# Six of sixteen convolution tiles of a hybrid layer projected once, by channels, with the taps behind

## The chip, the cores and the metric

The kernel is one program on the 8 cores of one Trainium2 chip. There is no communication: each core computes 64 of the 512 positions of all 4 sequences. The metric is the device time of the slowest core in microseconds, the median over several runs. Before the change it is 123.75 us (three runs, 123.43 to 123.82).

## The reference, cut to what matters

A layer of four residual blocks works on `x` of 4 x 512 x 128: a Mamba-like block, a mixture of 8 experts, an attention over the 4 sequences, and the experts again. The change is mostly in the first block:

```
h = rms(layernorm(x)) * g_in
z, x, B, C, dt_raw = split(h @ W_in.T)            # 256, 256, 8*64, 8*64, 8
x = silu(conv1d(x, conv_w, 4 taps, causal, per channel) + conv_b)
dt = softplus(mean over a head's 32 channels of (dt_raw @ W_dt.T + b_dt))
logA = -exp(A_log) * dt                           # decay of a position and head
# state of a head: h_t = exp(logA_t) h_(t-1) + B_t x_t^T
y = C_t h_t + D * x_t
out = residual + rms(y * silu(z)) * g_out @ W_out.T
```

The kernel computes for its own 64 positions of each sequence one sum over all positions ahead of them: every earlier position contributes B x^T times its decay up to the own chunk. `W_B` is applied after the sum: it gathers h x^T first.

## The kernel before, in words

**Tiles.** A core has a window of 512 positions of 4 sequences, 16 tiles of 128 rows (position) by 128 model channels. Tiles 0 and 1 hold the first 64 positions of the four sequences, tiles 2 and 3 the own 64, tile 4g to 4g+3 (g = 1 to 3) 128 positions of each of the four sequences. They are normalized (`h`), transposed by TensorE (`turn`) and split into a rounded high and a trailing low half of a faster float type (`hT`, `hP`), as every product with them is made of three matmuls: high x high, high x low, low x high (`product`, L1108).

**Convolution.** Projection and taps are one: `WxT` holds W_x times the tap, for each of 4 taps. A tile is 4 taps x 3 = 12 matmuls of 128x256 into a PSUM bank, rows are positions (`conv_tile`). Tiles go in eight pairs (`PAIRS`). VectorE adds the convolution's bias (`biased`, L757) to a pair, ScalarE applies SiLU (L563), VectorE multiplies by the decay factors (`weighted`, L845), TensorE gathers h^T x into four sums (`gather`, L1178). Own tiles 2 and 3 are pair (2, 3) and have no gather; the last pair's bias comes from a matmul with a bias row (L1113).

**Step sizes.** `step_size` makes two matmuls of 16 columns for a tile, put between the taps of the convolutions 0 to 3. Then VectorE `steps_in`, ScalarE `softplus`, VectorE `log_rates`, the sums over later positions on TensorE (L1265 to L1273), ScalarE Exp (`dec`, L557): all weighting waits for it.

**Own positions.** `A2` (GpSimd, L395) and a matmul with `after_half` give the decay differences, Exp gives `M`, GpSimd masks it (L417). B and C of the own positions are projected (`project`), their products G multiply M (`weigh`). `own_sums` is M times x. D times x is made on GpSimd (`xD`, L421) and added by VectorE (`base`). `state` applies W_B to the scaled sums `Zs`, `Sb` holds the state by blocks, `inter` multiplies it with C. `joined` and `own_part` make y.

**Order.** Each engine has its queue written out by hand, in order; semaphores tie them. Nothing is planned by a program. ScalarE and SP issue the DMAs at the start. `keep_busy` are matmuls whose result is unused, put where TensorE would wait. PSUM has eight banks: turnA, turnB (`pT`), convA to convC (`pX`), stateEven, stateOdd (`pZ`), small (`pS`).

**Attention.** After the first experts: `turn_rows`, 7 matmuls of filler, a bias row of the output, products for k and q (L1472), two of four value products (L1476), lengths and scores with 16 columns each (L1484 to L1495), the other two value products, 20 matmuls of filler (L1186), then the weighted values (L1504).

## Time and profile before

| | us |
|---|---|
| median of the runs | 123.75 |
| the profiled execution | 124.09 |
| its span on the slowest core (core 5) | 122.3 |
| spans of the eight cores | 119.5 to 122.3 |
| TensorE busy | 109.4 (89%) |
| VectorE busy | 76.3 (62%) |
| ScalarE busy | 53.1 (43%) |
| GpSimd busy | 32.8 (27%) |

The profile is one execution on the slowest of the cores. The span runs from its first to its last instruction; the profiled execution's time holds 1.8 us more. PE is TensorE's matmuls, PEld its weight loads, DVE VectorE, ACT ScalarE, POOL GpSimd. Matmuls are pipelined, and a busy TensorE is not one at its peak. The granted clock is 1.00 at 2.4 GHz and 0.50 at 1.2 GHz. The first block takes from 0 to about 69 us, the experts to 85, the attention to 104, the experts again to the end.

### The profile page before, as it was taken

How to read it: one execution, taken by the hardware profiler on the slowest of the kernel's cores; microseconds unless marked ns; L12 is line 12 of the kernel's file. 1: busy time of each engine (PE TensorE's matmuls, PEld its weight loads, DVE VectorE, ACT ScalarE, POOL GpSimd, SP SyncE). 2: the span in 40 equal slices, each digit the busy share in tenths (PEclk: the TensorE clock that was granted, in tenths of full speed). 3: DMA queues.
4: the chain of work that ended last, by engine and by line, in shares of the span. 5: the costliest groups of instructions: out<-in, count | busy, mean ns of one | idle time of the engine just before them, and what ended most of it. 6: DMA issues, size and time to landing. Idle time of an engine off the chain costs nothing.

```text
span 122.3 us, 2367 instructions; the slowest of 8 cores (119.5 to 122.3 us)
## 1 busy us (share of the span) xinstructions
PE 109.4 (89%) x902; PEld 100.2 (82%) x902; DVE 76.3 (62%) x227; ACT 53.1 (43%) x120; POOL 32.8 (27%) x59
## 2 busy tenths in 40 slices
PE   0069899997999999999999799999989999999992
PEld 0069699996999998998877688989879998798991
DVE  0078299769392935723596769896626653678972
ACT  0451769641467942219114719690151201167500
POOL 6254034794930040003641310220300200302100
PEclk9999999999999999999999999999998559999999
DMA  2897961000000000000000000000000000000001
GB/s 57 179 314 165 314 246 41 0 0 0 3 0 5 0 0 5 0 0 0 0 5 0 3 5 0 0 0 3 0 0 5 0 0 0 0 0 5 0 0 43
DMA packets 2221, 4.28 MB, mean 35 GB/s; under 512 B 521, under 2 KB 1185, under 8 KB 2082
## 3 DMA queue, kind: packets, MB, share of 16 engines
q1 hardware_dynamic: 1616, 3.77, 10.8%
q10 hardware_dynamic: 594, 0.36, 1.1%
q8 instruction: 7, 0.11, 0.4%
q14 instruction: 4, 0.03, 0.1%
HBM read 4.00 MB, written 0.13 MB: 34 GB/s over the span
## 4 chain that ended last, share of the span: by engine, by line
PE 70%; DVE 16%; DMA 5%; ACT 3%; issue 3%; POOL 1%; DVEq 0%
PE convA L1108 10%; PE convB L1108 8%; PE stateEven L1186 7%; DMA cols<-in_cols 5%; PE stateOdd L1419 4%; PE stateEven L1178 3%; PE turnA L1108 3%; PE convC L1108 2%; PE turnB L1108 2%; PE small L1419 2%; PE stateOdd L1495 2%; PE stateOdd L1178 2%; PE convC L1321 2%; DVE after_half L812 1%; POOL lr L345 1%
## 5 line engine op out<-in xcount | busy, mean ns | idle before, releaser
L1186 PE MATMUL stateEven<-WxT 128*128 128x256 f32 x72 | 12.9, 332 | 0.0
L1108 PE MATMUL convA<-WxT,hT 128*128 128x256 f32 x84 | 12.5, 292 | 0.0
L345 POOL TENSOR_TENSOR lr<-lv,minus_half 128x1 f32<-128x1 f32 (+1 forms) x10 | 7.5, 750 | 16.1 <-DVE lv L911 11.9
L1186 PEld LDWEIGHTS stateEven<-WxT 128*128 128x128 f32 x72 | 11.3, 231 | 0.1
L1108 PEld LDWEIGHTS convA<-WxT,hT 128*128 128x128 f32 x84 | 10.9, 189 | 0.2
L705 DVE BATCH_NORM_STATS2 bst<-x 128x6 f32<-128x128 f32 x16 | 3.5, 281 | 7.0 <-DMA x<-in_x 7.0
L443 POOL TENSOR_SCALAR xc<-xc 128x512 f32<-128x512 f32 x4 | 2.5, 614 | 19.0 <-ACT xc L637 19.0
L1194 PE MATMUL small<-headmean,cols 128*8 128x4 f32 x4 | 0.2, 166 | 7.3 <-DMA cols<-in_cols 7.3
L563 ACT ACTIVATE xc<-xc 128x512 f32<-128x512 f32 x7 | 4.2, 623 | 5.6 <-DVE xc L757 5.6
L987 DVE SCALAR_TENSOR_TENSOR xc<-xc,xs 128x512 f32<-128x512 f32 (+1 forms) x10 | 6.0, 620 | 0.8
L845 DVE TENSOR_TENSOR xs<-xc,dec 128x512 f32<-128x512 f32 x6 | 4.0, 686 | 3.9 <-ACT xc L563 3.9
L1194 PEld LDWEIGHTS small<-headmean,cols 128*8 128x8 f32 x4 | 0.2, 89 | 7.2 <-issue 7.2
L1108 PE MATMUL convB<-WxT,hT 128*128 128x256 f32 x36 | 5.4, 293 | 0.0
L1419 PE MATMUL stateOdd<-wdn,xc 128*128 128x128 f32 x32 | 5.3, 289 | 0.0
L1178 PE MATMUL stateEven<-xs,h 128*128 128x256 f32 (+1 forms) x16 | 5.0, 404 | 0.0
L1419 PE MATMUL small<-wdn,xc 128*128 128x128 f32 x32 | 4.9, 275 | 0.0
L1178 PE MATMUL stateOdd<-xs,h 128*128 128x256 f32 (+1 forms) x16 | 4.7, 385 | 0.0
L395 POOL TENSOR_TENSOR A<-laR,tri 128x512 fp32r<-128x512 f32 x4 | 4.5, 1163 | 0.6 <-DVE laR L804 0.6
L1419 PEld LDWEIGHTS stateOdd<-wdn,xc 128*128 128x128 f32 x32 | 4.2, 191 | 0.5
L1108 PEld LDWEIGHTS convB<-WxT,hT 128*128 128x128 f32 x36 | 4.6, 189 | 0.0
L1419 PEld LDWEIGHTS small<-wdn,xc 128*128 128x128 f32 x32 | 4.2, 192 | 0.0
L426 POOL TENSOR_TENSOR e<-sz,dec 128x512 f32<-128x512 f32 x1 | 1.1, 1138 | 11.2 <-ACT sz L617 11.2
(314 smaller groups left out, 293.8 us busy)
## 6 DMA issues: line engine op xcount, KB each, us to landing
x<-in_x SPq DMA_DIRECT2D x4, 256.0 KB, 6.8
gu_raw<-in_gu SPq DMA_DIRECT2D x1, 1024.0 KB, 13.2
wzbc<-in_wzbc SPq DMA_DIRECT2D x1, 640.0 KB, 10.8
wdn<-in_dn SPq DMA_DIRECT2D x1, 512.0 KB
attw<-in_att SPq DMA_DIRECT2D x1, 256.0 KB
wx<-in_wx ACTq DMA_DIRECT2D x1, 128.0 KB, 6.7
conv_bias<-in_bias ACTq DMA_DIRECT2D x1, 128.0 KB, 7.4
WoT<-in_wo SPq DMA_DIRECT2D x1, 128.0 KB
```

The source lines that it names most:

```text
L345: pool.tensor_tensor(dst, src, minus_half[:, 0:n], ALU.pow).then_inc(done[1], 1)
L395: pool.tensor_tensor(A2[:, a, g, :, :, :], parity(laR[:, a, :].bitcast(F32), g).unsqueeze(3).to_broadcast([P, NOWN, NPAIR, CH]), tri[:, :] ...
L443: pool.tensor_scalar(up[:, e, :], up[:, e, :], GLU_LIMIT + 1.0, 1.0 - GLU_LIMIT, ALU.min, ALU.max).then_inc(clip_ready, 1)
L563: act.activation(x_pair, x_pair, ACT.Silu).then_inc(xc_ready, 1)
L705: ins = dve.bn_stats(bst[:, i, :], x[:, i, :])
L845: dve.tensor_tensor(by_head(xs[:, a:z + 1, :]), by_head(xc[:, a:z + 1, :]), per_head(dec[:, a * H:(z + 1) * H], 2), ALU.mult).then_inc(xs_ ...
L987: dve.scalar_tensor_tensor(av[:, e, part], up[:, e, part], 1.0 - GLU_LIMIT, gs[:, e, part], ALU.max, ALU.mult).then_inc(done, 1)
L1108: ins = pe.matmul(dst, left(a), right(b), start=start and n == 0, stop=stop and n == 2, skip_group_check=shared_bank)
L1178: ins = pe.matmul(sum_bank(b), h[at:at + k, i, :], xs[at:at + k, i, :], start=n == 0, stop=i >= NT - NB, skip_group_check=True)
L1186: pe.matmul(pZ[0][:, 0:rows.shape[1]], weights, rows, start=True, stop=True)
L1321: ins = pe.matmul(pX[2][:, k * P:(k + 1) * P], wzbc[:, WB + k * P:WB + (k + 1) * P], Zs[:, k, 2 * t:2 * t + 2, :].rearrange("p b c -> p (b ...
L1419: ins = pe.matmul([pZ[1], pS][t][:, 0:DM], av[:, e, t * P:(t + 1) * P], wdn[:, e, :], start=False, stop=e == E - 1)
```

## The change

Six tiles (8, 9, 10 and 12, 13, 14) are no longer convolved by rows. For each of two position groups g = 2, 3 and each half k of the 256 channels there is a *unit*: three matmuls with W_x (rounded and trailing, without taps) as stationary operand project three tiles at once, channels on the partitions and 3 x 132 positions along the bank. ScalarE multiplies by the first tap and adds the bias (`first_tap`), VectorE adds the other three taps from shifted views of the bank (`unit_taps`), ScalarE applies SiLU to both units of a group, TensorE transposes back to rows (`turned_unit`), VectorE weights out of PSUM (`weighted_unit`), and the gather is as before. Ten tiles stay: pairs (4, 5), (6, 7), (0, 1) as before, (11, 15), 2 and 3 with the bias by matmul.

The step sizes of tiles 8 to 15 come ahead of all units on TensorE, and so on each engine the steps of that chain stand ahead of the units' work, behind the pairs' biases. D x is no longer computed: GpSimd makes eye x D and adds it to M, and `base` goes. `after_half` and `tri` are made by GpSimd (they were VectorE's), and the low halves of W_B and W_C too. The own tiles' shifted copies go into a tensor of their own (`hO`) in two groups of three copies, the second behind a wait for `xres`. `wxT` (128 KB) is one more DMA on ScalarE's queue, and the waits for the small weights are joined (`wx_in`, `side_in`). `Sb` is cleared late. The scaled sums are two on ScalarE and two on VectorE, both halves of the expert weights are rounded ahead of the last own tile, and state 0 stands behind the last tile. In the attention all four value products come directly behind k and q with the bias row behind them, their copy ahead of the root of the lengths; the filler is 4 instead of 7 and 24 instead of 20.

Tiles, views and banks:

```diff
-PAIRS = [(4, 5), (6, 7), (0, 1), (8, 9), (2, 3), (12, 13), (10, 11), (14, 15)]
+PAIRS = [(4, 5), (6, 7), (0, 1), (11, 15)]
+UNITS = [(k, g) for g in (2, 3) for k in range(2)]
+UB = 3
...
+        def acc(g):
+            return xc[:, 4 * g:4 * g + UB, :].rearrange("p b c -> p (b c)").rearrange("p (k b l) -> p k b l", k=KI, b=UB)
+
+        def unit_bank(n):
+            return pX[n % 3][:, 0:UB * (TAPS + P)].rearrange("p (b l) -> p b l", b=UB)
...
+        conv_bank = [pX[0], pX[1], pX[2], pX[1]]
+        own_bank = [pX[0], pX[1]]
+        turned_bank = [pX[2], pX[0], pX[1], pX[2]]
```

TensorE, the new functions and the new order up to the tail:

```diff
+            def unit(n):
+                k, g = UNITS[n]
+                at = CH + (g - 1) * P - 1
+                pe.wait_ge(hT_ready, g)
+                if n < 3:
+                    pe.wait_ge(xb_ready, n + 1)
+                else:
+                    pe.wait_ge(u_done, n - 2)
+                pe.wait_ge(wxu_made, 1)
+                product(unit_bank(n), lambda a: WxU[:, a, k * P:(k + 1) * P],
+                        lambda a: hT[:, a, 0:UB, at:at + TAPS + P]).then_inc(u_psum, 1)
+
+            def turned_unit(n):
+                k, g = UNITS[n]
+                pe.wait_ge(acc_ready, g - 1)
...
+                for b in range(UB):
+                    ins = turned(turned_bank[n][:, b * P:(b + 1) * P], acc(g)[:, k, b, :])
+                ins.then_inc(r_psum, 1)
...
-            conv_tile(2, 1, group=2)
+            conv(2, 1)
+            for i in range(8, 16):
+                step_size(i)
+            unit(0)
+            unit(1)
...
-            conv_tile(3, 0, group=3)
+            unit(2)
...
+            project(wB, 0, M_exp)
+            unit(3)
+            conv(3, 0, biased=True)
+            pe.wait_ge(xs_ready, 1)
+            gather(PAIRS[0])
+            pe.wait_ge(xs_ready, 2)
+            gather(PAIRS[1])
+            pe.wait_ge(xs_ready, 3)
+            gather(PAIRS[2])
+            project(wC, 1, bc_ready)
+            conv(3, 1, biased=True)
+            pe.wait_ge(u_done, 3)
+            turned_unit(0)
+            turned_unit(1)
...
+            turned_unit(2)
+            turned_unit(3)
+            pe.wait_ge(r_done, 2)
+            gather(range(8, 8 + UB))
...
+            conv_tile(OWN_T, own_bank[0][:, 0:DI], biased=True).then_inc(x_psum, 1)
...
+            gather((*range(12, 12 + UB), *PAIRS[3]), last=True)
+            conv_tile(OWN_T + 1, own_bank[1][:, 0:DI], biased=True).then_inc(x_psum, 1)
...
             state(0)
-            conv_tile(LAST, 0)
-            gather(6)
-            pe.wait_ge(xb_ready, LAST)
-            conv_tile(LAST, 1)
             own_sums(0)
-            gather(7)
+            state(1)
             inter(0)
-            state(1)
             own_sums(1)
```

The sums over later positions stand between `unit(2)` and `project(wB, ...)`, the products G between `turned_unit(1)` and `turned_unit(2)`, the gate (`sz`) between the two own tiles. `conv(3, 0)` first waits for `u_done` 2. ScalarE:

```diff
+            def first_tap(n):
...
+                act.activation(acc(g)[:, k, :, :], unit_bank(n)[:, :, 1:1 + P], ACT.Identity, bias=cols[:, bias_at:bias_at + 1],
+                               scale=cols[:, at:at + 1]).then_inc(u_first, 1)
...
+            copy(wB[:, HI, :], wzbc[:, WB:WB + H * DS], wBC_hi)
+            act.wait_ge(brow_zero, 1)
+            copy(brow[0:1, :], bias[:, :], brow_hi)
+            act.wait_ge(res_ready, 1)
+            beside(own_tiles, half_tiles(PAD)[:, :, NB:, :], range(PAD), taps_beside)
+            softplus(WHOLE, dt_z, dt_ln)
+            first_tap(0)
+            first_tap(1)
...
+            copy(wC[:, HI, :], wzbc[:, WC:WC + H * DS], wBC_hi)
+            first_tap(2)
             act.wait_ge(sums_psum, 1)
             act.activation(dec[:, :], pS[:, 3 * P:], ACT.Exp).then_inc(dec_ready, 1)
...
             silu(0)
             silu(1)
             silu(2)
+            states(BT, 0)
+            first_tap(3)
+            silu_units(2)
+            states(CT, 1)
+            direct_silu(3, pair(xc, 3), conv_bank[3][:, :].rearrange("p (t c) -> p t c", t=2))
...
+            silu_units(3)
```

Behind them follow the gate's SiLU, both halves of the expert weights, the SiLU of tile 2, the scaled sums 0 and 2 and the copies of `Sb`. VectorE:

```diff
+            def unit_taps(n):
+                k, g = UNITS[n]
+                for tap in range(1, TAPS):
...
+                    ins = dve.scalar_tensor_tensor(acc(g)[:, k, :, :], unit_bank(n)[:, :, 1 + tap:1 + tap + P], cols[:, at:at + 1],
+                                                   acc(g)[:, k, :, :], ALU.mult, ALU.add)
...
             biased(0)
             trailing(2, slice(0, NB), hT_ready)
...
+            trailing(3, slice(0, NB), hT_ready)
+            biased(1)
+            biased(2)
             steps_in(WHOLE, (dt_psum, NG - 1), dt_z)
+            dve.wait_ge(brow_hi, 1)
+            dve.tensor_tensor(brow[32:33, :], bias[:, :], brow[0:1, :].bitcast(F32), ALU.subtract).then_inc(brow_made, 1)
             log_rates(WHOLE, dt_ln, la_ready)
...
+            unit_taps(0)
+            unit_taps(1)
...
             weighted(0)
             weighted(1)
+            weighted(2)
+            unit_taps(2)
+            unit_taps(3)
...
+            weighted_unit(0)
+            weighted_unit(1)
+            weighted(3)
+            weighted_unit(2)
+            weighted_unit(3)
             weigh(0)
             weigh(1)
```

GpSimd, from A2 on (the low half of W_x stands ahead of A2):

```diff
+            pool.wait_ge(wBC_hi, 1)
+            pool.tensor_tensor(wB[:, LO, :], wzbc[:, WB:WB + H * DS], wB[:, HI, :].bitcast(F32),
+                               ALU.subtract).then_inc(wBC_made, 1)
...
+            masked(0)
+            pool.wait_ge(wBC_hi, 2)
+            pool.tensor_tensor(wC[:, LO, :], wzbc[:, WC:WC + H * DS], wC[:, HI, :].bitcast(F32),
+                               ALU.subtract).then_inc(wBC_made, 1)
+            masked(1)
+            pool.wait_ge(row_in, 16)
+            for g in range(2):
+                ins = pool.tensor_tensor(eyeD[:, g], eye[:, :].unsqueeze(1).unsqueeze(1).to_broadcast([P, NOWN, NPAIR, CH]),
+                                         row("dskip").rearrange("p (k two) -> p k two", two=2)[:, :, g].unsqueeze(
+                                             1).unsqueeze(3).to_broadcast([P, NOWN, NPAIR, CH]), ALU.mult)
+            link(ins)
+            for g in range(2):
+                pool.wait_ge(weighed, g + 1)
+                pool.tensor_tensor(M[:, g, :, :].rearrange("p a l -> p (a l)"), M[:, g, :, :].rearrange("p a l -> p (a l)"),
+                                   eyeD[:, g].rearrange("p t k l -> p (t k l)"), ALU.add).then_inc(W_ready, 1)
+            pool.wait_ge(W_ready, 2)
+            pool.memset(Sb[:, :, :, :, :], 0.0).then_inc(sb_zero, 1)
```

TensorE in the attention:

```diff
-            keep_busy(7, WxT[:, HI, 0, 0:P], WxT[:, HI, 0, :])
+            keep_busy(4, WxT[:, HI, 0, 0:P], WxT[:, HI, 0, :])
...
-            keep_busy(20, WxT[:, HI, 0, 0:P], WxT[:, HI, 0, :])
+            keep_busy(24, WxT[:, HI, 0, 0:P], WxT[:, HI, 0, :])
```

## Rows read from the trace of the kernel before

**Rows 1.** View of the cores: span, mean granted clock of TensorE
```profile
core 4: 120.8 us, clock 1.000
core 5: 122.3 us, clock 0.972
```
**Rows 2.** Page, part 4: the chain's shares by engine
```profile
PE 70%; DVE 16%; DMA 5%; ACT 3%; issue 3%; POOL 1%; DVEq 0%
```
**Rows 3.** Windows: stretch, length, busy PE, PEld, DVE, ACT, POOL, granted clock, DMA
```profile
38.00:46.00 8.00, 8.00 (x63) 7.79 (x62) 4.08 (x8) 6.32 (x11) 1.45 (x1) 1.00 0.00 0
```
**Rows 4.** Chain in order of time: start, length in us, engine, written tile, line
```profile
18.59 0.12 PE small L1137 x2
...
24.17 0.53 PE turnA L1103 x4
...
27.04 1.80 DVE after_half L812
...
29.43 0.73 PE turnA L1239 x2
...
37.13 0.32 PE small L1273 x2
...
38.99 2.88 PE convB L1108 x24
...
54.99 0.89 PE convC L1321 x8
...
60.09 0.33 PE convA L1113
...
67.08 0.43 DVE y L900
```
**Rows 5.** Timeline: start, length, engine, line, operation, idle before it
```profile
17.39 3.15 ACT L520 ACTIVATE wgu<-wgu 128x488 fp32r<-128x488 f32 x6
19.50 1.01 POOL L345 TENSOR_TENSOR lr<-lv,minus_half 128x4 f32<-128x4 f32 x1 [3.10 <-DVE lv L711]
25.45 0.75 DVE L730 SCALAR_TENSOR_TENSOR hT<-turnA,cols,hT 128x512 fp32r<-128x512 f32 x1 [1.57 <-ACT hT L467]
30.20 0.60 ACT L549 ACTIVATE M<-turnA 128x512 f32<-128x512 f32 x1 [2.92 <-PE turnA L1239]
32.16 2.53 POOL L417 TENSOR_TENSOR M<-M,tri 128x512 f32<-128x512 f32 x2
33.55 1.70 DVE L829 TENSOR_TENSOR A<-wzbc,A 128x512 fp32r<-128x512 f32 x1
```
**Rows 6.** One line's instructions: ns shortest/median/longest, first and last start
```profile
L395 POOL TENSOR_TENSOR A<-laR,tri x4: 1048/1052/1499, 23.4 to 26.4; 128x512 fp32r<-128x512 f32 x4
```
**Rows 7.** Groups by line and form: count, busy us, mean ns of one
```profile
L770 DVE SCALAR_TENSOR_TENSOR wgu<-turnA,cols,wgu 128x256 fp32r<-128x256 f32 x2 | 1.0, 479 | 2.1 <-ACT wgu L467 2.1
L467 ACT ACTIVATE Zs<-stateEven,cols 128x256 f32<-128x256 f32 x2 | 0.9, 475 | 5.2 <-PE stateOdd L1178 5.2
L845 DVE TENSOR_TENSOR xs<-xc,dec 128x512 f32<-128x512 f32 x6 | 4.0, 686 | 3.9 <-ACT xc L563 3.9
L467 ACT ACTIVATE wgu<-gu_raw 128x1024 fp32r<-128x1024 f32 x2 | 2.1, 1051 | 0.0
```
**Rows 8.** Chain in order of time, in the attention
```profile
88.61 0.83 PE stateEven L1186 x7
89.44 0.25 PE small L1113
...
95.34 1.04 PE convA L1476 x4
96.38 4.27 PE stateEven L1186 x20
```
**Rows 9.** Timeline, ScalarE's second copy of aT
```profile
88.65 0.38 ACT L467 ACTIVATE aT<-convB 128x256 f32<-128x256 f32 x1 [0.40 <-PE convB L1103]
```
**Rows 10.** Windows, columns as in rows 3, in the attention
```profile
93.00:101.00 8.00, 8.00 (x44) 8.00 (x44) 4.79 (x14) 1.36 (x4) 1.08 (x1) 0.57 0.00 0
```

More of the change, by code:

```diff
@@ L380, in _ @@
             for tile, op, pattern, mult in ((after, ALU.is_gt, [[-1, P]], 1), (upto_half, ALU.is_ge, [[1, P]], -1)):
-                pool.affine_select(out=tile[:, :], in_=ones[:, :], compare_op=op, fill=0.0, base=0,
-                                   pattern=pattern, channel_multiplier=mult)
+                ins = pool.affine_select(out=tile[:, :], in_=ones[:, :], compare_op=op, fill=0.0, base=0,
+                                         pattern=pattern, channel_multiplier=mult)
+            link(ins)
+            for half in range(2):
+                r = slice(half * CH, (half + 1) * CH)
+                pool.tensor_copy(eye[r, :], ident[r, r])
+                pool.tensor_copy(after_half[r, r], after[r, r])
+                pool.memset(after_half[r, (1 - half) * CH:(2 - half) * CH], 0.0)
+                link(pool.tensor_copy(tri[r, :], upto_half[r, r]))
             pool.affine_select(out=earlier[:, :, :], in_=ones[:, 0:E * E].rearrange("p (i j) -> p i j", i=E),
@@ L515, in _, with beside @@
             copy(hown[:, :], pT[0][:, TOK:], hown_ready, col("gin"))
-            for tap in range(PAD):
-                n = CH - (PAD - tap)
-                for a in (HI, LO):
-                    ins = act.activation(half_tiles(tap)[:, a, :, CH - n:], half_tiles(PAD)[:, a, :, 0:n].bitcast(F32),
-                                         ACT.Copy)
-            ins.then_inc(taps_beside, 1)
-            act.wait_ge(wzbc_in, 16)
-            copy(wB[:, HI, :], wzbc[:, WB:WB + H * DS], wB_hi)
+            def beside(tiles, source, taps, done):
+                for tap in taps:
+                    n = CH - (PAD - tap)
+                    ins = act.activation(tiles(tap)[:, :, :, CH - n:], source[:, :, :, 0:n].bitcast(F32), ACT.Copy)
+                ins.then_inc(done, 1)
+            beside(lambda tap: half_tiles(tap)[:, :, 0:NB, :], half_tiles(PAD)[:, :, 0:NB, :], range(PAD), taps_beside)
+            act.wait_ge(side_in, SIDE)
+            copy(WxU[:, HI, :], wxT[:, :], wxu_hi)
             tasks = [0]
@@ L1169, in gather, with conv @@
[L1169 to L1172 removed]
+                return ins
+            def conv(n, c, group=None, biased=False):
+                if n == 3 and c == 0:
+                    pe.wait_ge(u_done, 2)
+                ins = conv_tile(PAIRS[n][c], conv_bank[n][:, c * DI:(c + 1) * DI], group, biased=biased)
+                if c:
+                    ins.then_inc(x_psum, 1)
@@ L1173, in gather @@
+            def gather(tiles, last=False):
+                for i in tiles:
                     parts = [(2 * i + half, half * CH, CH) for half in range(2)] if i < 2 else [((i - 4) % NB, 0, P)]
                     for b, at, k in parts:
-                        if n == LAST - 1:
-                            pe.wait_ge(zs_ready, 2)
-                        ins = pe.matmul(sum_bank(b), h[at:at + k, i, :], xs[at:at + k, i, :], start=n == 0,
+                        ins = pe.matmul(sum_bank(b), h[at:at + k, i, :], xs[at:at + k, i, :], start=i in PAIRS[0],
@@ L1241, in _, with project @@
                 ins.then_inc(diff_psum, 1)
-            pe.wait_ge(xb_ready, 1)
-            conv_tile(3, 0, group=3)
-            def project(weights, made, done, free):
-                pe.wait_ge(made, 1)
+            unit(2)
+            def project(weights, n, free):
+                pe.wait_ge(wBC_made, n + 1)
                 for g in range(2):
```

355 lines of the change are left out of this document (162 added, 193 removed).

## The prediction

> **What bounds the kernel now.** First the view of the cores: core 5 is the slowest, 122.3 us; core 4, whose clock never falls, takes 120.8 [rows 1]. Then the shares of the chain that ended last: TensorE holds 70% of the span [rows 2]. The windows say what it is short of: from 38 to 46 us TensorE is busy for all of 8 us, VectorE for 4.1, GpSimd for 1.5 [rows 3]. What counts there is how many columns TensorE streams. The chain in order of time gives prices [rows 4]: a pair of convolution tiles is 24 matmuls in 2.88 us, so a tile costs 1.44. Sixteen of them are 23 of the 43.9 us between 16.6 and 60.4 us. TensorE is held once there, until 29.4, by VectorE's copy of after_half (1.80 us).
>
> All clock times are core 5's in the profiled execution (124.09 us; span 122.3, 1.8 outside). The runs have a median of 123.75, 0.34 lower: I take the shift from the profile and subtract it from the median.
>
> **TensorE's own work.** Six tiles go: 6 x 1.43 = -8.6 us. Four units come, each of three matmuls with 396 columns. The trace has no such length. 256 columns take 0.12 us (2.88/24), two of 512 take 0.73 [rows 4]: between 0.12 and 0.36 each, 1.4 to 4.3 us for twelve. In proportion to its columns 0.12 becomes 0.18, which I take: +2.1. Twelve transposes of 128x128 come: four take 0.53, +1.5. A bias row costs 0.33 when the queue behind it waits; now four are spread among matmuls instead of two, about 0. Step sizes (0.12 for two matmuls), gathers, projections and the gate keep their number and change places. So some 5 us of work go from TensorE; the queues decide how much of it shows.
>
> **The step sizes' chain.** Until 27.7 us (second tile of pair 2) TensorE's queue is the old one. ScalarE and VectorE have no more work there than before. GpSimd builds `tri` and `after_half` in a hole of 3.1 us [rows 5], about ten small operations, which I put at 2 us; up to the whole hole they cost nothing, since the decay differences are asked for at 29.8 and A2 is ready at 28. The 128 KB of W_x transposed may cost 0 to 0.4 us of early DMA. From there, engine by engine, adding durations of rows 4 to 7:
> TensorE: step sizes 8 to 15 until 28.7, units 0 and 1 29.8, decay differences 30.9, unit 2 31.4.
> VectorE: low halves of hT 28.05 (no longer behind the blocked copies), two biases, steps 29.95, bias row 30.9.
> ScalarE: W_B 27.9, bias row 28.8, three strided copies (0.53 each [rows 5]) 30.45, softplus 31.35. The new wait for xres ahead of these copies is met at 28.3 by GpSimd and costs nothing; with GpSimd 1 us later it costs 0.5, as softplus stands behind it and the rates and sums wait for that.
> VectorE's rates end at 32.5 and TensorE's sums at 33.6 instead of 37.45 [rows 4]. TensorE idles 0.6 here, in place of the 0.9 that went at 29.4.
>
> **Units on VectorE and ScalarE.** A tap is one 128x384 operation from PSUM and SBUF. 128x256 takes 0.48 [rows 7] and 128x512 0.75 [rows 5], so 0.61, 0.64 with the wait between dependent ones, 1.9 for three. A first tap on ScalarE lies between 0.47 (256) and 0.60 (512): 0.54. ScalarE: two first taps 32.45, two Exp 33.65, W_C 34.3, third first tap 34.8, decays 35.1, table 36.4, SiLU of pairs 0 to 2 at 37.0, 37.6, 38.1. VectorE: taps of units 0 and 1 until 34.4 and 36.25. TensorE: B's projection 35.1, unit 3 35.7, then 0.6 of waiting for unit 1's bank, tile 11 until 37.8.
>
> **GpSimd and VectorE collide.** From the first Exp (33.05) GpSimd has a mask (1.28), W_C's low half (1.05 to 1.28), a mask and two products eye x D of the same size: busy until 39. From 37.0 VectorE weights pairs 0 to 2 (0.69 each [rows 7]), two SBUF operands. Such an operation, W_C's low half, took 1.70 us from 33.55 on, started under the second mask and ended 0.56 after it [rows 5]; and one of the four A2 products took 1.50 against 1.05 [rows 6], beside VectorE's W_B. The trailing of hT, with one operand in PSUM, kept its 0.75 beside A2. So the taps run free and the weighting is held: pair 0 until 38.55 behind the first product, pair 1 until 40.35 behind the second, pair 2 until 41.0. TensorE's gathers idle twice for 0.75, +1.5 against no collision.
> The Trainium skill (SBUF — State Buffer, Who interferes with whom) states a rule that speaks against this change: a VectorE instruction with two SBUF inputs and a GpSimd one that reads SBUF exclude each other, the later blocks fully; one with a single SBUF input doesn't contend. The 1.70 and the 0.75 agree. With the rule the time is the forecast's, without it 1.4 us less.
>
> **To the last tile.** TensorE: gathers 0 to 2 until 42.1, C's projection 43.6, tile 15 45.15, six transposes 45.95 (VectorE has the taps of units 2 and 3 at 42.9 and 44.8), the G products 47.8, six transposes 48.5, three gathers 50.0, tile 2 51.6, gate 52.5, five gathers 54.85, tile 3 56.4. Off the path: ScalarE's SiLU of the second two units ends at 46.7, asked for at 47.8; GpSimd adds D to M until 52. ScalarE now rounds both halves of the expert weights (1.05 each [rows 7]) ahead of the scaled sums: due at 56.05, TensorE comes at 56.4. This cover of 0.35 us is thin; beyond it the cost is one to one. The last tile ends at 56.4 instead of 60.4: **-4.0**.
>
> **The tail.** Before, y of tile 1 is complete at 67.5, 7.1 us after the last tile [rows 4]. Now the last gather lies ahead of that tile, but state 0 (0.89 [rows 4]) behind it: states and own sums 59.4, inter 60.1, y of tile 0 61.0, ScalarE's square 61.6, its copy of Sb 62.05 (now the late one), inter 62.75, y of tile 1 63.65. That is 7.25: **+0.15.**
>
> **Attention.** The filler of 7 matmuls and the bias row end at 89.69, though ScalarE had aT at 89.03 [rows 8, 9]; with 4 fillers and the row moved back the k and q products start 0.55 earlier. Two value products (1.04) leave the place ahead of the filler of 20 (4.27, at half clock), which becomes 24: at 0.21 each +0.85, so -0.2; at full clock (core 4) VectorE sets the pace and ScalarE's value copy leaves the place ahead of ep, -0.2 too. I take **-0.75**, bounds 0 (aT's users late elsewhere) and -2.2 (a full clock on the slowest core).
>
> **Sum**: -4.0 + 0.15 - 0.75 = -4.6; 123.75 - 4.6 = 119.15, forecast **119.2 us** (profiled span 117.7).
>
> **Rivals.**
> A. *No collision*: weighting and products pass each other, 1.4 us back, 117.8. For it: both engines hang on ScalarE's moments. Against it: counted from the first Exp, weighting comes after 4.0 us and GpSimd is busy for 5.7 to 6.3, wherever that Exp lies.
> B. *ScalarE and VectorE become the bound from 28 to 46.* ScalarE has hardly 1 us free between 27 and 43, the taps 0.3 before the G products. With taps of 0.75, the four units take 1.7 longer; ScalarE's new operations at their upper end add 0.5; DMA and the wait for xres 0.4. The gain sinks to 2.0, 121.7.
> C. *The clock falls in new sparse stretches*, the other side. On core 5 the mean granted clock from 93 to 101 us was 0.57, between full and half, after matmuls of 16 columns [rows 10]: there the 20 fillers took 4.27. Now sixteen 16-column matmuls, idle time and the sums lie together at 28 to 34, and nothing dense follows 56.4 for 7 us. From 0.57 over 8 us, 6.9 us at 1.2 GHz, worth 3.4; one such spell over dense work at each place costs 6.8: 126.0. It decides from 9.2 us at half clock. Against it: core 5's mean of 0.972 over 122.3 us is a loss of 3.4 us of clock, and the 8 us of rows 10 hold all of it (0.43 x 8), so the old sums and the old tail, as sparse, ran at full clock, as everything did on core 4 [rows 1].
> D. *No change*: waits for banks and queues take all of it, 123.6.
>
> **Chances.** Forecast 0.48, A 0.16, B 0.22, D 0.05, C 0.09. The likeliest case's own range is 118.2 to 120.3. The range leaves out C, D and the best half of A: 117.4 to 122.4. What the measurement tells from no change is some 0.3%, 0.4 us: faster 0.87, same 0.04, slower 0.09.
>
> **What would show it.** The chain from 30 to 56 us mostly TensorE; 0.18 us for a matmul of 396 columns; sums done near 33.6 (beyond 35 the step sizes' part is wrong); weightings of pairs 0 and 1 above 1 us beside eye x D (0.69: A); taps near 0.61 (0.75: B); last tile's end near 56.4, y of tile 1 7.2 us later; k and q products 0.5 us sooner after aT. A granted clock below 1 ahead of 90 us is C. I am wrong if TensorE waits over 4 us in all between 28 and 56, or a 396-column matmul takes over 0.25.

## The result, and the profile after

The changed kernel takes 120.69 us (median of 4 runs, 120.42 to 121.21) against 123.78 us for the kernel before, run beside it (4 runs, 123.43 to 124.06). The ratio is 0.9756, with a 95% interval of 0.9715 to 0.9798: about 3.0 us faster, between 2.5 and 3.5. The forecast was 119.2 us (a ratio of 0.963), so a third of the expected 4.6 us is missing.

The slowest of eight cores sets the time, and the start of each core and its stretches at 1.2 GHz differ from run to run. I therefore use two more measures. The *mean span of the cores* (its standard error in brackets, the cores counted as independent) is 121.04 us for before (0.10; the 88 cores of its runs beside e1 to e4) and 117.58 after (32 cores, 0.21): -3.46. Before was run again beside each group of experiments, and its mean there is 121.04 (e1 to e4), 120.79 (e5 to e8), 121.06 (e9 to e11) and 120.81 (e12): between kernels of different groups, 0.25 us says nothing. A core with a mean clock below 0.95, one each in e2, e9 and e12, is left out of these means. The ratios leave out runs in the chip's slower state (three of e1's six, one each of e2's, e9's and e10's, one of before's beside e12) and the mean spans of the changed kernels do not; e1's other three runs alone have the ratio 0.9638 and the mean span 117.00. The *distances* are differences between two moments of the timeline on one core.

View of the cores of the kernel after (compare [rows 1]):

```profile
core 1: 118.0 us, clock 0.986
...
core 3: 119.0 us, clock 0.971
...
core 5: 116.0 us, clock 0.971
```

The page's fourth part, shares of the chain by engine, where before [rows 2] had TensorE with 70%:

```profile
PE 65%; DVE 13%; ACT 8%; DMA 7%; issue 3%; POOL 1%; ACTq 1%; DVEq 0%
```

Windows of core 3 after, columns as in rows 3:

```profile
30.00:38.00 8.00, 7.58 (x53) 6.94 (x52) 6.97 (x15) 7.68 (x16) 5.53 (x8) 1.00 0.01 2
38.00:46.00 8.00, 7.46 (x47) 5.69 (x46) 6.46 (x12) 3.68 (x7) 1.55 (x2) 1.00 0.00 0
46.00:54.00 8.00, 8.00 (x103) 7.15 (x102) 5.91 (x9) 1.93 (x5) 3.24 (x3) 1.00 0.01 2
...
88.00:96.00 8.00, 8.00 (x50) 7.93 (x50) 5.69 (x16) 1.59 (x5) 1.18 (x1) 0.69 0.01 2
```

VectorE is busy for 6.46 us of the second stretch where [rows 3] had 4.08, and ScalarE for 7.68 of the first. TensorE is still busy for 7.5 of each 8 us. The granted clock of core 3 is 1.00 from 12 to 88 us, up to the attention.

The chain of waits of core 3 in order of time (start, length, engine, written tile, line), the counterpart of [rows 4, 8]:

```profile
1.72 7.88 DMA win_dt<-in_wdt
...
28.38 1.70 PE small L1197 x16
...
38.56 1.54 DVE xs L901
...
56.76 0.31 PE convB L1173
...
64.11 0.44 DVE y L963
...
86.05 0.70 PE turnB L1558 x2
...
87.18 0.89 PE convA L1561 x8
...
91.94 5.31 PE stateEven L1264 x24
```

The last tile ends at 57.07 and y of tile 1 at 64.55. What stands out is the row at 91.94: 24 filler products, work that computes nothing, hold 5.31 us of the chain. The timeline of core 3 shows what they held back. VectorE's weighted values (two operations, the first ready at 95.52) were there 1.53 us before TensorE's first sum of them:

```profile
94.83 1.29 DVE L1150 TENSOR_TENSOR gu_raw<-avv,pp 128x512 f32<-128x512 f32 x2
...
97.05 1.43 PE L1586 MATMUL convB<-ident,gu_raw 128*128 128x128 f32 x8
```

The distances, means of the eight cores of one profile each (in brackets, and in the last row, what most cores show):

| from, to | before | after | change | forecast |
|---|---|---|---|---|
| start, first tile | 16.4; 16.1 in e11 | 16.7 | see e11 | 0 to 0.4 |
| first tile, end of the sums | (20.88) | (17.02) | -3.86 | -3.85 |
| first tile, end of the last tile | (43.82) | (40.11; one core 39.56) | -3.7 | -4.0 |
| last tile, y of tile 1, core 3 | 7.09 | 7.46 | +0.4 | +0.15 |
| y of tile 1, aT | 21.5 | 21.5 | 0 | 0 |
| aT, k and q products | 0.60 | 0.05 | -0.55 | -0.55 |
| k and q, first sum of weighted values | 9.52; 10.8 on two cores, 8.96 on one | 9.81; 11.0 to 11.4 on four | +0.3 | -0.2 |

In the last row the plain means are 9.77 and 10.46. They differ by more than 0.3 because a long stretch at 1.2 GHz fell there on two cores of before and on four of after; +0.3 compares cores with a short one. On a core without any the distance is 8.96 in before and 9.26 in e4 and e8, which have after's attention: +0.3 again.

### The profile page after: what moved, and what is told of

It is laid out like the page before. It is cut to its first block, busy times and chain, and to the rows that moved or that the text cites. A ratio compares the mean times of both kernels' runs of the same rounds, so it can differ in the third digit from the quotient of the medians.

```text
span 119.0 us, 2300 instructions; the slowest of 8 cores (116.0 to 119.0 us)
## 1 busy us (share of the span) xinstructions
PE 105.7 (89%) x857; PEld 95.4 (80%) x857; DVE 78.9 (66%) x224; ACT 54.6 (46%) x122; POOL 41.3 (35%) x76
## 4 chain that ended last, share of the span: by engine, by line
PE 65%; DVE 13%; ACT 8%; DMA 7%; issue 3%; POOL 1%; ACTq 1%; DVEq 0%
PE convB L1168 7%; DMA win_dt<-in_wdt 7%; PE stateEven L1264 6%; PE convA L1168 5%; PE stateOdd L1506 4%; PE stateEven L1256 3%; PE convC L1168 2%; PE turnA L1168 2%; PE small L1506 2%; PE small L1197 2%; PE stateOdd L1256 2%; PE convC L1413 2%; PE stateOdd L1579 2%; PE turnB L1168 2%; PE convA L1283 2%
## 5 line engine op out<-in xcount | busy, mean ns | idle before, releaser
L1264 PE MATMUL stateEven<-WxT 128*128 128x256 f32 x73 | 13.4, 338 | 0.0
L1264 PEld LDWEIGHTS stateEven<-WxT 128*128 128x128 f32 x73 | 11.8, 238 | 0.1
L1168 PE MATMUL convB<-WxT,hT 128*128 128x256 f32 x48 | 7.0, 290 | 0.4 <-DVE xc L850 0.4
L1168 PEld LDWEIGHTS convB<-WxT,hT 128*128 128x128 f32 x48 | 6.1, 189 | 0.8 <-DVE xc L850 0.8
L470 POOL TENSOR_TENSOR M<-M,Sb 128x512 f32<-128x512 f32 x2 | 2.5, 1276 | 11.1 <-DVE M L917 11.1
L1264 PE MATMUL stateEven<-ident 128*128 128x128 f32 x22 | 4.0, 339 | 0.0
L1256 PEld LDWEIGHTS stateEven<-xs,h 128*128 128x128 f32 (+1 forms) x16 | 2.7, 188 | 1.7 <-DVE xs L901 1.1
L706 ACT ACTIVATE xs<-turnA,guba 128x256 f32<-128x256 f32 x8 | 3.4, 472 | 1.3 <-PE turnA L1168 1.3
```

What stands on the lines that cost most here:

```text
L470: pool.tensor_tensor(M[:, g, :, :].rearrange("p a l -> p (a l)"), M[:, g, :, :].rearrange("p a l -> p (a l)"), eyeD[:, g].rearrange("p t k ...
L706: ins = act.activation(gl[:, e, :], pT[q % 2][:, (e % 2) * TOK:(e % 2 + 1) * TOK], ACT.Silu, bias=guba[:, 2 * e:2 * e + 1], scale=GLU_ALPHA)
L1168: ins = pe.matmul(dst, left(a), right(b), start=start and n == 0, stop=stop and n == 2, skip_group_check=shared_bank)
L1256: ins = pe.matmul(sum_bank(b), h[at:at + k, i, :], xs[at:at + k, i, :], start=i in PAIRS[0], stop=i >= NT - NB, skip_group_check=True)
L1264: pe.matmul(pZ[0][:, 0:rows.shape[1]], weights, rows, start=True, stop=True)
```

## The experiments

**e1: the load of the step sizes' weights on a wait of its own.** The chain above says that the tap products waited for `win_dt`.

```diff
-            act.dma_start(win_dt[:, :], wdt_d).then_inc(wx_in, 16)
+            act.dma_start(win_dt[:, :], wdt_d).then_inc(dt_in, 16)
...
-            pe.wait_ge(wx_in, 2 * 16)
+            pe.wait_ge(wx_in, 16)
...
+            pe.wait_ge(dt_in, 16)
             pe.wait_ge(wm_made, 1)
```

> The changed kernel, but the tap products wait for W_x alone and the step-size weights' DMA (win_dt) is waited for where it is used, as before. Theory S (the joined wait holds the start): in the changed kernel the tap products stood 1.12 us idle at 9.64 us behind win_dt; apart, the first convolution starts some 0.3 to 1 us earlier counted from the arrival of cols, and the time is 0.3 to 0.8 us less than 120.7, so about 120.1. Rival T (the traffic of the added 128 KB holds W_x itself, the joined wait is met anyway): the idle time ahead of the tap products stays, released by W_x, and the time stays 120.7 +- 0.3.

The median is 120.36 us, the mean span of the cores 117.39 (0.12) against 117.58 (0.21): no difference that these runs can tell. The tap products start at 9.51 us on the mean of the cores (after: 9.42). In each of the two profiles four cores wait for a load there, in e1 for W_x itself; the other four follow the fillers ahead of them without a gap. So the row of the chain names the load that came last of two which arrive together; parting them brings nothing that shows.

**e2: the attention in its old order.** The fillers (7 and 20), the bias row and two of the value products go back to where they stood in before, and so does ScalarE's copy of the values, behind the roots of the lengths (not shown in the cut).

```diff
-            keep_busy(4, WxT[:, HI, 0, 0:P], WxT[:, HI, 0, :])
+            keep_busy(7, WxT[:, HI, 0, 0:P], WxT[:, HI, 0, :])
...
+            bias_rows(pS[:, 0:DM], "att", start=True, stop=False)
...
-            for m in range(NB):
...
-            ins.then_inc(v_psum, 1)
-            bias_rows(pS[:, 0:DM], "att", start=True, stop=False)
...
+            values(0)
+            values(1)
...
+            values(2)
+            values(3).then_inc(v_psum, 1)
-            keep_busy(24, WxT[:, HI, 0, 0:P], WxT[:, HI, 0, :])
+            keep_busy(20, WxT[:, HI, 0, 0:P], WxT[:, HI, 0, :])
```

> The changed kernel with the attention's order, its value copy and its fillers (7 and 20) as before. My prediction held the new attention for 0.75 us better. By the two profiles, counted from aT to the first weighted-value product: 0.55 is won at k and q, and on cores with a long clock dip 0.2 to 1.5 us are lost behind it by 24 fillers. Theory U (the new fillers cost what the k and q start gives): time 120.7 +- 0.4, k and q 0.55 later after aT, the first weighted-value product at most 0.3 from its old distance of aT. Rival V (the new attention is a gain as predicted): 0.5 to 0.75 us slower than the changed kernel, 121.3 to 121.5.

121.32 us (120.33 to 124.01), ratio 0.9776 [0.9718, 0.9834]. Mean span 118.24 (0.14; one core with a clock of 0.944 left out), 0.66 above after, but with more long stretches at 1.2 GHz: 18 of 47 cores had a mean clock of 0.971, in after 8 of 32. Among the cores with 0.985 or 0.986 the spans are 117.83 and 117.64. In the trace aT to k and q is 0.59 again and the rest 9.79 instead of 10.47 on the mean; from aT to the first sum 10.39 against 10.52. The 0.55 is gained at the head of the attention and part of it given back before the sums. Taken by itself the time agrees with rival V (121.3 to 121.5), and 0.66 has a standard error of 0.25. I go by the distances, where cores with a stretch of the same length can be compared: from aT to the first sum it is 10.11 us in before and 9.86 in after with a short one, 9.55 and 9.31 (e4, e8) with none. The gain is 0.25 both times, and not 0.75.

**e3: GpSimd's eye x D behind VectorE's weightings.** One line.

```diff
             pool.wait_ge(row_in, 16)
+            pool.wait_ge(xs_ready, 3)
             for g in range(2):
                 ins = pool.tensor_tensor(eyeD
```

> The changed kernel with GpSimd's two products eye x D held until VectorE has weighted the pairs 0 to 2 (one wait). Theory W (the two engines exclude each other, as predicted, and TensorE pays): the three weightings take 0.65 to 0.7 us each instead of 1.54, 1.54 and 0.66, pair 0 is ready before tile 11 ends, TensorE's idle time there goes, and the last tile ends 0.5 to 0.9 us earlier; time 119.9 to 120.3. Rival X (weighting is late, but TensorE's queue is held by something else right behind, ScalarE's SiLU or a bank): weightings as short, last tile less than 0.2 us earlier, 120.5 to 120.8.

First tile to last tile falls from 40.11 to 39.24 us, on all eight cores. The time is 121.1 (120.39 to 121.59), ratio 0.9756 [0.9712, 0.9799]; the mean span 117.06 (0.21), 0.5 below after. Behind the last tile the distances of e3 are those of after (7.5, 21.5, 0.05, then 9.8 on cores with a short stretch at 1.2 GHz, and 19.7 from the first sum to the last operation of VectorE), so no later stage gives the gain back. The time doesn't show it, and the mean span, 0.52 lower with a standard error of 0.30, hardly does. In all six runs the slowest core was one with a mean clock of 0.971: 13 of the 48 were, and took 119.05 us, while the 25 with 0.985 took 116.14.

The collision in the kernel after, timelines of cores 3 and 5 (start, length, engine, line, operation, idle before it):

```profile
36.49 1.68 PE L1168 MATMUL convB<-WxT,hT 128*128 128x256 f32 x12 [0.42 <-DVE xc L850]
37.01 3.69 DVE L901 TENSOR_TENSOR xs<-xc,dec 128x512 f32<-128x512 f32 x3 [0.58 <-ACT xc L622]
37.03 2.52 POOL L464 TENSOR_TENSOR Sb<-eye,rows 128x512 f32<-128x512 f32 x2
38.70 0.70 PE L1256 MATMUL stateEven<-xs,h 128*128 128x256 f32 x2 [0.22 <-DVE xs L901]
40.15 0.70 PE L1256 MATMUL stateEven<-xs,h 128*128 128x256 f32 x2 [0.32 <-DVE xs L901]
...
34.53 3.60 DVE L901 TENSOR_TENSOR xs<-xc,dec 128x512 f32<-128x512 f32 x3 [0.56 <-ACT xc L622]
34.56 3.03 POOL L464 TENSOR_TENSOR Sb<-eye,rows 128x512 f32<-128x512 f32 x2
35.95 0.70 PE L1256 MATMUL stateEven<-xs,h 128*128 128x256 f32 x2
...
38.19 0.48 PE L1256 MATMUL stateEven<-xs,h 64*128 64x256 f32 x1 [0.25 <-DVE xs L901]
```

The same lines by source, core 3 and then core 5 (ns shortest/median/longest, first and last start):

```profile
L464 POOL TENSOR_TENSOR Sb<-eye,rows x2: 1057/1282/1506, 37.0 to 38.0; 128x512 f32<-128x512 f32 x2
...
L464 POOL TENSOR_TENSOR Sb<-eye,rows x2: 1492/1532/1572, 34.6 to 36.1; 128x512 f32<-128x512 f32 x2
```

And in e3, core 0, with GpSimd out of the way, VectorE's line by source, then the timeline:

```profile
L902 DVE TENSOR_TENSOR xs<-xc,dec x4: 683/686/693, 36.8 to 46.2; 128x512 f32<-128x512 f32 x4
```

```profile
36.81 1.90 DVE L902 TENSOR_TENSOR xs<-xc,dec 128x512 f32<-128x512 f32 x3 [0.55 <-ACT xc L623]
...
38.23 0.70 PE L1257 MATMUL stateEven<-xs,h 128*128 128x256 f32 x2
```

Three weightings take 3.69 or 3.60 us beside the products and 1.90 alone. The first instructions of the two engines are recorded within 0.05 us of each other, VectorE's first on all eight cores, and which of them is held differs. On core 3 GpSimd's first product takes its usual 1.057 us and VectorE's first weighting 1.63; on core 5 that product takes 1.57, the weighting is through in 0.69, and TensorE waits only ahead of pair 2. Counted from the first tile, the gather of pair 2 starts at 24.23 us on core 3, at 23.68 on core 5 and at 23.38 in e3. So TensorE is 0.85 us later than in e3 in the first order and 0.30 in the second, and this is what is left at the last tile: 40.11 and 39.56 against 39.24. After shows the first order on seven cores of eight. In e1, e2, e4, e5 and e8 it is on 3, 7, 3, 3 and 5 of eight, so the share varies from run to run, and the mean of this distance over eight cores with it.

The row at 36.49 shows a wait that e3 leaves: TensorE stands 0.42 us ahead of tile 11, until VectorE has taken unit 1 out of its bank.

**e4: the step sizes of tiles 8 to 11 among the products of tile (2, 1)** instead of behind them.

```diff
-            conv(2, 1)
-            for i in range(8, 16):
+            conv(2, 1, group=2)
+            for i in range(12, 16):
```

> The changed kernel with the step sizes of tiles 8 to 11 back between the taps of the sixth tile, as before; those of 12 to 15 stay together. In the changed kernel the sixteen small matmuls took 1.70 us together (0.106 each), in the kernel before 0.06 each between taps. Theory Y (packed together they are not hidden behind longer matmuls, and the chain of step sizes hangs on them): eight of them 0.06 instead of 0.106, 0.37 us off TensorE and off the chain; steps read by VectorE 0.35 earlier, last tile 0.3 to 0.4 earlier, time 120.3. Rival Z (VectorE's two biases ahead of the steps, or ScalarE's copies, are the last to end there): steps at most 0.1 earlier, 120.6 to 120.8.

120.9 us, ratio 0.9748 [0.9702, 0.9795]; first tile to the sums 17.02 on the mean, as in after. TensorE's rows of e4, core 3, beside the chain's 1.70 us for sixteen in after:

```profile
27.32 0.28 PE L1197 MATMUL small<-Wc,hT 128*128 128x16 f32 x2
...
29.06 1.18 PE L1197 MATMUL small<-Wc,hT 128*128 128x16 f32 x10
```

Three of the pairs stand among the products now, and the rest ended at 30.24 us, 13.1 after the first tile as in after. TensorE had no gap to put them into, and the order made no difference to when the last step size was done.

**e5: 14 fillers instead of 24** between the scores and the sums of weighted values.

```diff
-            keep_busy(24, WxT[:, HI, 0, 0:P], WxT[:, HI, 0, :])
+            keep_busy(14, WxT[:, HI, 0, 0:P], WxT[:, HI, 0, :])
```

> 14 instead of 24 filler products between the score products and the values' sums. After has them 4.57 to 5.5 us long where TensorE's clock stands at 1.2 GHz, and they end 0.6 us (core 1) to 1.5 us (cores 0, 2, 3, 5) after VectorE's first weighted values. Theory F (the fillers overrun): they now end before the values, so from the k and q products to the first sum of weighted values it is 9.2 to 9.9 us on every core instead of 9.8 to 11.4; the slowest core gains about 1.0, the time falls to about 119.7. Rival G (they are needed): TensorE stands idle 1 to 2.5 us and then runs the sums, the projection and the second layer of experts, or part of them, at 1.2 GHz; the first sum comes earlier, but the end of the kernel doesn't, and the time is 120.7 or more.

121.13 us (120.11 to 121.48), ratio 0.9763 [0.9692, 0.9834]; mean span 117.56 (0.22), after's value. Both theories are right in half: k and q to the first sum is 9.51 on the mean instead of 10.47, and from there to VectorE's last operation it is 20.78 instead of 19.71. Timeline of core 0:

```profile
92.18 2.45 PE L1264 MATMUL stateEven<-WxT 128*128 128x256 f32 x14
96.08 2.08 PE L1586 MATMUL convB<-ident,gu_raw 128*128 128x128 f32 x8 [1.45 <-DVE gu_raw L1150]
97.95 1.92 PE L1586 MATMUL turnA<-ident,gu_raw 128*128 128x128 f32 x8
```

TensorE sat idle 1.45 us, and then eight products of 128 columns took 2.08 us where they take 1.05 to 1.16 at 2.4 GHz. Windows of core 0, 88 to 104 us:

```profile
88.00:96.00 8.00, 6.63 (x51) 6.14 (x49) 5.84 (x17) 2.36 (x7) 1.18 (x1) 0.83 0.01 2
96.00:104.00 8.00, 7.63 (x40) 6.70 (x41) 3.21 (x13) 1.09 (x4) 1.14 (x2) 0.74 0.00 0
```

The stretch at 1.2 GHz has moved from the fillers onto work. The fillers' number has to fit the gap.

**e6: tile 15 computes only its first tap.** Nine of its twelve products are left out.

```diff
-                for tap in range(TAPS):
+                for tap in range(1 if i == PAIRS[3][1] else TAPS):
```

> Tile 15 of the convolution computes only its first tap (9 of its 12 products are left out, 0.126 us each, 1.13 us), so its output is not the convolution's. Everything else as in after. Theory T (from the end of the sums on TensorE sets the pace): conv start to the end of the last tile falls by 1.0 to 1.13 from 40.1 (or 39.56) us. Rival V (VectorE or ScalarE sets it, the prediction's rival B): it falls by less than 0.3.

First tile to last tile: 38.92 on the mean against 40.04. The collision had the second order on two cores here and on one in after; within one order the difference is -1.02 to -1.06, and nine of twelve products of a tile (1.42 us in the chain) are 1.07. A single run took 119.2 us. So TensorE sets the pace from tile 15 to the last tile; the stretch ahead of tile 15 is not tested by this.

**e7: the units without tap 2.** 2.6 us less work for VectorE.

```diff
-                for tap in range(1, TAPS):
+                for tap in (1, 3):
```

> VectorE leaves out tap 2 of each of the six tiles by channels (six instructions of 0.64 us in four units: 4 x 0.64 = 2.6 us less on VectorE), so those tiles lack one tap. Everything else as in after. Theory T (TensorE sets the pace, ScalarE's SiLU the first weighting): tile (3,0) starts 0.42 earlier at most, and conv start to the end of the last tile falls by 0 to 0.6. Rival V (VectorE sets it): it falls by 1.3 or more.

The distance is 39.5 to 39.6 on all cores, the lower of the two values that after shows. All eight cores show the second order of the collision, for a reason that I don't know, and core 5 of after, with the same order and all of VectorE's work, has the same distance, 39.56. A single run took 121.64 us. VectorE's row of core 1 shows the time it had left over:

```profile
its engine sat idle before it (us, times) until:
  ACT xc L622: 1.9, 1
```

It finished its taps and stood 1.9 us waiting for ScalarE's SiLU of pair 0 (0.58 in after). TensorE's wait of 0.42 us ahead of tile 11 is gone in e7, but it stands as much longer ahead of the gathers, until the colliding weightings are done. So 2.6 us of VectorE's work bound nothing beside the collision, and against rival B VectorE is not the bound of the stretch; whether those 0.42 us could be had without the collision, and ScalarE alone, wasn't tried.

**e8: W_x transposed loaded later.**

```diff
-            act.dma_start(wxT[:, :], wxt_d).then_inc(side_in, 16)
...
             copy(Wm[:, :], pS[0:H, 0:H], wm_made)
+            act.dma_start(wxT[:, :], wxt_d).then_inc(side_in, 16)
```

> The 128 KB load of W_x transposed is issued by ScalarE behind the tap diagonals (about 7 us) instead of fourth on its queue at 2.4 us. Theory S (it competes with W_x, which TensorE's tap products wait for): the tap products start at 8.9 us on the mean of the cores as before the change, not 9.4 to 9.7, and the time falls by 0.3 to 0.5. Rival N (the two have nothing to do with each other; the start scatters by itself): the mean stays within 9.3 to 9.7, the time at 120.7. If the load lands after 17 us, the copy of it on ScalarE comes late and the projections wait: then conv start to sums grows beyond 17.02.

120.13 us, ratio 0.9738 [0.9668, 0.9809], mean span 117.40 (0.19), within the error of after. The tap products start at 9.27 us on the mean (9.42), the first tile at 16.67 as in after; first tile to the sums stays at 17.02. The late load does no harm; what it does for the start stands at e11.

**e9, e10, e12: the findings together.** e9 is after with e1's and e3's edits (not shown in the cut) and 20 fillers.

```diff
-            keep_busy(24, WxT[:, HI, 0, 0:P], WxT[:, HI, 0, :])
+            keep_busy(20, WxT[:, HI, 0, 0:P], WxT[:, HI, 0, :])
```

> Three edits of after together: GpSimd's eye x D behind the weightings, the step-size weights' load on a wait of its own, 20 instead of 24 fillers. Theory T: conv start to the end of the last tile is 39.24 us on every core; from the k and q products to the first sum of weighted values 9.2 to 9.4 on cores with a short stretch at 1.2 GHz (fillers no longer overrun) and 10.2 to 10.6 on cores with a long one (after: 9.8 and 11.0 to 11.4), with no new stretch at 1.2 GHz behind, since TensorE stands idle 0.3 us at most; the time about 119.9. Rival G (each filler that goes costs clock later): from the sums to the end it is more than 19.7 us on the mean, and the time is 120.7 or more.

120.23 us (119.25 to 122.75), ratio 0.9686 [0.9628, 0.9744]; mean span 116.51 (0.15), 1.07 below after. The distance is 39.24 on all cores; k and q to the first sum 9.46 on the mean, 10.56 on the one core with a long stretch at 1.2 GHz; from there to VectorE's last operation 19.74, where after has 19.71: nothing given back. Timeline of e9, core 0, where the first values are ready at 93.59 and the sums start 0.13 later:

```profile
89.74 4.14 PE L1265 MATMUL stateEven<-WxT 128*128 128x256 f32 x20
92.89 1.29 DVE L1151 TENSOR_TENSOR gu_raw<-avv,pp 128x512 f32<-128x512 f32 x2
93.72 1.08 PE L1588 MATMUL convB<-ident,gu_raw 128*128 128x128 f32 x8
```

e10 has e9's other edits and puts two value products and the attention's bias row behind the scores, with 18 fillers; ScalarE's copy of the values goes behind the roots again (not shown in the cut):

```diff
+            values(0)
+            values(1)
...
+            values(2)
+            values(3).then_inc(v_psum, 1)
+            bias_rows(pS[:, 0:DM], "att", start=True, stop=False)
+            keep_busy(18, WxT[:, HI, 0, 0:P], WxT[:, HI, 0, :])
```

> As e9, and the value products 2 and 3 and the bias row of the attention's output stand behind the score products, as two of the values did before the change, with 18 fillers. Theory O (the products and the bias row ahead of the head sums are what makes the scores later than before): from the k and q products to the scores it is 5.2 to 5.3 us on undisturbed cores instead of 5.5, the first sum 0.2 to 0.3 earlier than in e9, the time 0.2 to 0.3 below it. Rival E (the order has no effect because VectorE's products or ScalarE's copies end last): the same time as e9 within 0.1.

120.19 us, ratio 0.9727 [0.9671, 0.9782]; mean span 116.67 (0.17). The scores end 5.20 us behind k and q on every core, in e9 5.51 on most. The changed order had made the scores late by what was expected, 0.3. But the sums start at 9.60, no earlier than in e9. Timeline of e10, core 0:

```profile
91.08 0.69 PE L1563 MATMUL convA<-attw,aT 128*128 128x128 f32 x4
91.70 0.32 PE L1173 MATMUL small<-brow,ones_r 64*128 64x128 f32 x1
91.95 3.92 PE L1264 MATMUL stateEven<-WxT 128*128 128x256 f32 x18
95.71 1.05 PE L1592 MATMUL convB<-ident,gu_raw 128*128 128x128 f32 x8
```

The values moved behind the scores take 0.9 us of the same place, so 18 fillers at 1.2 GHz still overran VectorE's first weighted values, ready at 94.92, by 0.8 us. e12 takes three more out, and e8's late load in.

> As e10, with 15 fillers instead of 18 and W_x transposed loaded later as in e8. In e10 the fillers ran at 1.2 GHz (18 in 3.92 us on core 0) and ended 0.8 us after the first weighted values. Theory O2: on such cores the sums of weighted values start 0.6 us earlier (9.0 us behind the k and q products instead of 9.6) and the rest of the kernel, 19.65 us, is unchanged; the time is 119.4 to 119.7. Rival G2: TensorE now stands idle ahead of the sums on some cores, as with 14 fillers in e5, the clock falls behind them, the mean from the sums to the end grows by 0.5 or more, and the time is 120.2 or more.

119.83 us (119.32 to 120.43), ratio 0.9674 [0.9628, 0.9721]; mean span 115.97 (0.17), 1.6 below after and 5.1 below the 121.04 of before. k and q to the first sum came to 9.43 in its profile instead of 9.0, since two cores drew a long stretch (10.16 and 10.26) and the others took 8.95 to 9.30; from there to VectorE's last operation it is 19.85, 0.14 above after, so a little is given back. It has the shortest mean span of the kernels here; by its ratio it can't be told from e9, and counted from the runs of before beside each it is 4.8 us below before and e9 4.6, with an error of 0.2 each.

**e11: the kernel before once more,** for its start.

> The kernel before once more, for a second sample of its start. Theory N (the start scatters by itself): the mean over the cores of the start of the tap products is 9.2 or more and the first convolution starts at 16.6 or later, as in the profiles with the change. Rival S (something of the change delays W_x): 8.9 and 16.4 again, or less.

A single run, of 122.92 us. Its first tile starts at 16.11 us on the mean (in the first profile 16.41), its tap products at 9.02 (8.87). By now there are enough profiles to sort them by core (mean start of the tap products, standard error):

| kernels | cores | tap products start |
|---|---|---|
| before, e11 | 16 | 8.94 (0.13) |
| with the change, early load of W_x transposed | 80 | 9.48 (0.07) |
| with the change, late load (e8, e12) | 16 | 9.13 (0.17) |

So the start doesn't just scatter, as I had thought: the change makes it about 0.5 us later, and rival S holds in that. That the 128 KB load is the cause is likely, not settled: moving it gives 0.35 back, twice its standard error. The landing of W_x itself, where the traces have it, fits: 8.29 us (0.21) in the two profiles of before, 9.01 (0.17) in e1, e9 and e10 with the early load, 8.38 (0.41) in e12 with the late one. It also stands against this that the other distances (-3.7, +0.4, -0.25) already sum to -3.55 and the mean spans differ by -3.46 (0.23), which leaves only 0.1 for the start.

## Why the prediction was right for the most part, and where it missed

The sign, the mechanism and most of the sum came out. Behind the first tile (16.6 us in the forecast's clock, 16.98 on core 3 after) the forecast's moments and the measured ones are:

| end of | forecast | core 3 after |
|---|---|---|
| step sizes 8 to 15 | 12.1 | 13.1 |
| ScalarE's strided copies | 13.9 | 13.5 |
| sums | 17.0 | 17.0 |
| tile 11 | 21.2 | 21.5 |
| weighting of pair 1 | 23.8 | 23.1 |
| projection of C | 27.0 | 27.0 |
| products G | 31.2 | 31.4 |
| tile 2 | 35.0 | 35.2 |
| tile 3 | 39.8 | 40.1 |

*TensorE's own work.* A product of 396 columns was put at 0.18 us; three take 0.55 to 0.64 up to the next instruction, 0.18 to 0.21 each. The bound it had to stay under was 0.25.

*Step sizes' chain.* Two errors cancelled, which is luck. I read 0.12 us for a pair of step-size products from a chain row, where it is only the part that nothing else covered; sixteen take 1.70 us, 0.21 a pair. That is 0.7 of the 1 us by which TensorE was later than forecast; the other 0.3 it had lost before the first of them. ScalarE's copies, which I had as the later of the two, were 0.4 earlier. The sums ended where forecast, now released by TensorE's last step size.

*Units.* Taps on VectorE 0.61 (forecast 0.61), first taps on ScalarE 0.66 to 0.69 (forecast 0.54, outside my upper end of 0.60); this had cover. Here are the rows of core 3 by source:

```profile
L850 DVE SCALAR_TENSOR_TENSOR xc<-convA,cols,xc x6: 610/618/618, 32.7 to 43.7; 128x384 f32<-128x384 f32 x6
...
L589 ACT ACTIVATE xc<-convA,cols x2: 658/668/677, 31.5 to 38.8; 128x384 f32<-128x384 f32 x2
```

*The collision* came as forecast, rival A didn't: two weightings of some 1.5 us each beside eye x D, and taps with one operand in PSUM at their usual length. TensorE lost 0.87 us to it (e3) where I had 1.5 against no collision, since it had other work for part of the time. That smaller loss made up for tile 11, 0.3 late, and for gathers that take 3.0 us even without it (e3) where the forecast had 2.8, so the agreement at the projection of C is in part luck. The Trainium skill (SBUF — State Buffer, Who interferes with whom) says that of two such instructions the issue order decides which one blocks; the traces agree that one of the two is held until the other is through (GpSimd's product takes 1.06 us on core 3 and 1.57 on core 5, VectorE's weighting 1.63 and 0.69), but they don't show the order of issue: VectorE's instruction is recorded first on all eight cores, by 0.01 to 0.05 us.

*Last tile*: -3.7 instead of -4.0. No single step holds the 0.3; it builds up in tenths behind the projection of C.

*The early load*, named with 0 to 0.4 us and summed as 0, costs some 0.35 of a start 0.5 later (e11), as far as the runs tell.

*The tail*: +0.4 instead of +0.15. Inter 0 starts 0.2 later than forecast and the joined add `y` takes 0.56 instead of the 0.43 of [rows 4], so y of tile 0 is 0.3 late; the copy of `Sb` behind the square was foreseen.

*Attention: this step failed.* It was -0.75 and is some -0.25 by the distances (e2). The head, -0.55, is exact. The error is the term "-0.2" behind it, which is +0.3. I counted the two value products (1.04 us) out of the place ahead of the fillers, and left them uncounted where they arrived with the bias row, ahead of the head sums: the scores end 5.51 us behind k and q instead of 5.20 (e10 undoes it). And I balanced the 1.04 against four fillers at 0.21 as if the place had to be filled; but already in before the sums started 0.3 to 1.4 us after VectorE's values were ready on seven of the eight cores, behind fillers that ran in part at 1.2 GHz, and 0.5 to 1.5 us on all eight in after. Fillers at the half clock can be a bound by themselves: with four fewer, e9 has 9.33 where after has 9.81.

The steps that missed (0.3, 0.25 and 0.5 us) are 1.05 of the 1.5 us missing from the median. The median fell by 3.1 us and the mean core by 3.46; the interval of the ratio, 2.5 to 3.5 us, holds both, so whether the slowest core gained less than the mean is open. I took a shift of one core for the shift of the slowest, whose scatter I had not counted. Rival C didn't come: the granted clock stayed 1.00 from 28 to 62 us on core 3, through the sixteen 16-column products and the sums. Rival D is out by the interval.

## What to carry to other kernels

Count an instruction that moves twice: where it leaves and in the place where it arrives, ahead of whom. Size filler products by the gap at the clock they will run at: too many (24) hold the work back by 0.5 to 1.5 us, too few (14) gave 1 us back as half clock over real work; 15 to 20, fitted to the gap, gained (e9 is 0.55 us below e3 on the mean span, twice its standard error). Two instructions of VectorE and GpSimd that hold each other up and start on the same moment are worth ordering by a semaphore: one wait made the stretch 0.87 us shorter on seven cores, 0.32 on the eighth, and the same on all.

## What the runs showed that I had not expected

The clock falls in the attention in pieces: no stretch at 1.2 GHz, a short or a long one (mean clocks of 1.000, of 0.985 or 0.986, and of 0.971 over the span). It differs from core to core and from run to run in every kernel here, and in 67 of 97 runs the slowest core is one with a long stretch. A stretch of the kernel that became 0.87 us shorter on most cores (e3) left the time at 121.1 us, no lower than after's 120.69; the distances told it, where neither the slowest core of six runs nor, with an error of 0.3 us, the mean span did.
